# A message-passing layer on one core: from one column tile to two and a quarter, and from 384 row fetches in a body to 352

## The chip, the core and the metric

The kernel runs on one core of a Trainium2 chip. The metric is device time in microseconds (us), the median of several runs of the compiled program on the same inputs. One more execution was recorded by the hardware profiler; the rows quoted below come from it. The engines are TensorE (PE, matmuls and transposes), VectorE (DVE, elementwise), ScalarE (ACT, here almost only an issuer of transfers), GpSimd (POOL, the indirect gathers) and SyncE (SP, transfers).

## The reference

A graph layer over 12,500 nodes with 64 features and 212,500 edges, sorted by destination:

```python
h   = relu(layernorm(x))
msg = relu(concat([h[src], edge_attr], 1) @ W_pre + b_pre)   # 212500 x 128
z   = segment_sum(msg, dst) / max(deg, 1)
out = x + where(deg > 0, relu(z @ W_up + b_up) + h, h)
```

All in float32. `src` is random, so `h[src]` is a gather of 256-byte rows; `dst` is sorted, so the sum over edges falls into a moving window of nodes.

## The kernel before, in words

Edges are cut into 415 chunks of 512, four tiles of 128 edges each (`J = 4`; edge `4p + j` of a chunk sits on partition `p` of tile `j`). The first 15 chunks are unrolled, the other 400 come in 20 bodies of 20 chunks (`SC = 20`, the position in the body is `u`). Body 0 is unrolled; bodies 1 to 9 and 10 to 19 are two hardware loops on PE and DVE, with a short stretch of other work between the two (the tail of the edges, and two reductions that look for misplaced edges). POOL and ACT loop over bodies 1 to 19, SP over 2 to 19.

For chunk `n` each engine does this, in its own program order:

- SP (`load_next_edges`, line 325) loads the edge features into slot `n % 10` of the ring `comb`, once the transposes of the chunk that last used the slot are done (`turned`). So SP can be up to nine chunks ahead of PE.
- POOL (line 495) fetches `h[src]` for the chunk, one indirect gather for each tile of 128 edges. It may be just as far ahead.
- PE transposes the four tiles (line 655), counts degrees (696), sums the messages of the chunk before into a window (685), and multiplies by `W_pre` (661).
- DVE copies the transposed tiles out of PSUM (line 1010), makes the one-hot matrix of the next chunk (1003), adds the window of the chunk before to the accumulator (1031) and makes the message from the product (1016).

In two chunks of a body (`u` of 6 and 16) DVE stages 300 finished nodes for PE's projection (lines 703 and 704), and in two (`u` of 8 and 18) it finishes them (`finish`, line 1056 on).

POOL does not gather everything. In bodies 1 to 19 the fourth tile of four chunks is fetched otherwise:

- By rows, at `u` of 3, 10 and 17 (`ROW_U`). Each edge's row is one small transfer of 256 bytes whose address is read into a register first (`load_offsets`, line 302; `fetch_rows`, line 310). SP issues the first 56 of the 128 rows, spread over the chunks before in the parts of `row_parts`, ACT the other 72 (`fetch_tile`).
- By columns, at `u` of 18 (`COL_U`). DVE holds all transposed nodes in SBUF, two nodes to a column, and copies one column for each edge by a register (`load_places`, line 978, reads 8 of them; `copy_columns`, line 987, copies them), 8 columns in each of 16 chunks. `choose_half` (line 995) then clears the half that is the other node's, with a row that SP has broadcast (`load_halves`), and PE multiplies the result by `w_twice` (line 673), which is `W_pre`'s node part twice, one above the other. Such a tile needs no gather, and its node part is not transposed.

The order is set by program order on each engine and by the semaphores named here; there is no planner.

Of the kernel before, what the change touches and what calls it, by code (L numbers as in the profile page):

```python
# [5 lines left out]
def gnn_kernel(nc, x, src, dst, edge, W_pre, b_pre, W_up, b_up, out):  # L6
# [70 lines left out]
    assert all(len(at) * COL_PART == P and at[-1] < u for at, u in zip(COL_AT, COL_U))  # L77
    assert len({(U + u) % RING for u in ROW_U + COL_U} | {U - 1, RING - 1}) == ROW_TILES + COL_TILES + 2

# [48 lines left out]
    half_table = nc.dram_tensor("half_table", [BODIES, COL_TILES * P], f32)  # L128
# [3 lines left out]
    with ExitStack() as ctx:  # L132
# [3 lines left out]
        def sem(name):  # L136
            return ctx.enter_context(nc.semaphore(name))
# [50 lines left out]
        row_src = acc[0:BODIES, 1, ZERO_PAST:ZERO_PAST + (ROW_TILES + COL_TILES) * CHUNK].bitcast(i32).rearrange(  # L188
            "i (r e) -> i r e", r=ROW_TILES + COL_TILES)
# [3 lines left out]
        col, col_h, col_half = ([sb(f"{name}{c}", [P, P]) for c in range(COL_TILES)] for name in ("col", "col_h", "col_half"))  # L193
        w_twice = sb("w_twice", [P, F])

        col_off, own_half = sb("col_off", [BODIES, COL_TILES * P], i32), sb("own_half", [P, 1])
# [25 lines left out]
        src_f, src_p, src_k, src_h = (t[0:BODIES, 0:COL_TILES * P] for t in (  # L222
            more_res[0][:, :, :].rearrange("p s f -> p (s f)"), xh, upd, more_xh[0][:, :, :].rearrange("p s f -> p (s f)")))
# [42 lines left out]
        col_half_in, cols_copied, col_h_made = ([sem(f"{name}{c}") for c in range(COL_TILES)]  # L266
                                                for name in ("col_half_in", "cols_copied", "col_h_made"))
# [48 lines left out]
        def _(sp):  # L316
# [35 lines left out]
            for c, u in enumerate(COL_U):  # L352
                sp.dma_start(row_src[:, ROW_TILES + c, :], body_chunks[:, u, :]).then_inc(row_src_in, 16)
# [50 lines left out]
            def load_halves(i, c):  # L404

                if not isinstance(i, int) or i > 1:
                    sp.wait_ge(col_h_made[c], i - 1)
                    sp.sem_inc(col_loads_begun, 1)
                sp.dma_start(col_half[c][:, :], half_table[bass.ds(i, 1), c * P:(c + 1) * P].broadcast_to([P, P])
                             ).then_inc(col_half_in[c], 16)  # L410
# [806 lines left out]
```

## Time and profile before

| | |
|---|---|
| three runs | 2018.35 us median, 2015.36 to 2022.11 |
| profiled execution | 2019.84 us, of which the span of the trace is 2018.0 us |
| PE matmul | 1573.1 us busy, 78% |
| DVE | 1159.7 us busy, 57% |
| POOL | 1503.8 us busy, 75% |
| column copies (DVE) | 2432, 147 ns each in the page |
| row transfers | 4104 issued by ACT, 3192 by SP |
| gathers from `h_table` in the bodies (POOL) | 1524 |
| mean granted clock of TensorE | 0.782 of full speed |

Transfers that SP and ACT issue are not counted as busy time. A granted clock of 1.00 is 2.4 GHz, 0.50 is 1.2 GHz. A row of a timeline has the start and the length in us, and in brackets how long the engine had been idle and what ended it.

### The profile page before, as it was taken

The numbers are of one execution on the slowest core, as the hardware profiler recorded it, in microseconds if no ns is written. First come the engines' busy times: TensorE is split into PE (matmuls) and PEld (weight loads), VectorE is DVE, ScalarE is ACT, GpSimd is POOL, SyncE is SP. The second block draws the span as 40 slices with busy tenths as digits, with TensorE's granted clock in tenths as the row PEclk, the third lists the DMA queues.
The fourth block names the chain that finished last, engine by engine and source line by source line (L and its number), as shares of the span: only waits on it lengthen the run. The fifth ranks groups of instructions, "written<-read, shape, count | busy, mean of one in ns | idle before, by whom it ended". The sixth has DMA issues, their size and how long they took to land.

```text
span 2018.0 us, 53064 instructions
## 1 busy us (share of the span) xinstructions
PE 1573.1 (78%) x10747; PEld 1373.3 (68%) x10747; DVE 1159.7 (57%) x4635; ACT 65.3 (3%) x120; POOL 1503.8 (75%) x1593
## 2 busy tenths in 40 slices
PE   1789888888787888878878886868787877768678
PEld 0678777777676777767667675757676766667567
DVE  7456646565555556555557464646474655555556
ACT  6320000000000000000000000000000000000000
POOL 7777777777777777777777777777777777777773
PEclk9799767777777868687778687867786877787788
DMA  6333333323332323332333333232323332323231
GB/s 184 73 65 67 65 61 60 64 60 63 60 63 60 68 58 65 60 64 57 63 60 64 62 63 61 59 64 60 61 62 63 60 64 57 64 60 65 58 68 35
DMA packets 383115, 130.73 MB, mean 65 GB/s; under 512 B 353509, under 2 KB 356227, under 8 KB 382675
## 3 DMA queue, kind: packets, MB, share of 16 engines
q1 hardware_dynamic: 323830, 74.59, 17.5%
q0 software_dynamic: 50720, 52.01, 13.4%
q14 instruction: 340, 2.79, 0.5%
q10 hardware_dynamic: 8208, 1.07, 0.3%
q8 instruction: 17, 0.28, 0.1%
HBM read 121.08 MB, written 6.41 MB: 63 GB/s over the span
## 4 chain that ended last, share of the span: by engine, by line
SPq 62%; issue 18%; PE 11%; DVE 4%; POOL 1%; DMA 1%; ACTq 1%; ACT 1%; DVEq 0%; POOLq 0%
SPq L310 37%; SPq L302 11%; SPq L325 10%; PE bank L685 4%; PE bank L661 4%; POOL comb L495 1%; PE bank L655 1%; ACTq L310 1%; ACT nodes L560 1%; SPq L321 1%; SPq L396 1%; SPq L386 1%; PE bank L696 1%; SPq L387 1%; DMA h_part<-h_table 1%
## 5 line engine op out<-in xcount | busy, mean ns | idle before, releaser
L495 POOL DMA_INDIRECT comb<-h_table,src_idx x1524 | 1443.3, 947 | 466.3 <-issue 453.8
L685 PE MATMUL bank<-onehot,msg 128*128 128x64 f32 x3320 | 568.1, 326 | 23.9 <-DVE msg L1016 6.4
L661 PE MATMUL bank<-w_pre,comb_t 128*128 128x128 f32 x3168 | 561.4, 333 | 4.3 <-ACT comb_t L583 4.3
L685 PEld LDWEIGHTS bank<-onehot,msg 128*128 128x128 f32 x3320 | 504.4, 232 | 68.5 <-DVE msg L1016 42.2
L661 PEld LDWEIGHTS bank<-w_pre,comb_t 128*128 128x128 f32 x3168 | 498.9, 239 | 4.4 <-issue 4.4
L655 PE MATMUL bank<-ident,comb 128*128 128x128 f32 x1660 | 328.1, 333 | 201.8 <-DMA comb<-h_table,src_idx 97.9
L1010 DVE COPY comb_t<-bank 128x512 f32<-128x512 f32 x400 | 274.7, 687 | 298.4 <-PE bank L655 291.2
L1016 DVE TENSOR_TENSOR msg<-bank,b_neg 128x512 f32<-128x512 f32 x415 | 286.3, 690 | 225.0 <-PE bank L661 204.8
L655 PEld LDWEIGHTS bank<-ident,comb 128*128 128x128 f32 x1660 | 247.2, 174 | 225.4 <-issue 193.7
L696 PE MATMUL bank<-onehot,ones_half 128*1 128x64 bf16 x1660 | 129.1, 205 | 147.5 <-DVE onehot L1003 93.4
L696 PEld LDWEIGHTS bank<-onehot,ones_half 128*1 128x1 bf16 x1660 | 67.6, 86 | 245.5 <-issue 221.4
L1003 DVE TENSOR_TENSOR onehot<-bank,rel_cols 128x256 f32<-128x256 f32 x415 | 175.2, 422 | 101.9 <-issue 84.4
L987 DVE COPY col<-nodes 128x1 f32 x2432 | 221.2, 147 | 5.7 <-issue 4.7
L1031 DVE TENSOR_TENSOR acc<-acc,bank 128x128 f32 x415 | 119.5, 288 | 133.6 <-PE bank L685 122.5
L704 PE MATMUL bank<-b_last,sums 1*75 1x65 f32 x320 | 61.6, 277 | 0.0
L703 PE MATMUL bank<-w_up,sums 128*75 128x65 f32 x320 | 60.4, 276 | 0.1
L1056 DVE TENSOR_TENSOR xh<-x_part,h_part 75x256 f32<-75x256 f32 x40 | 16.8, 419 | 68.4 <-DMA h_part<-h_table 68.4
L495 POOL DMA_INDIRECT comb<-in_x_dram,first_idx x40 | 39.6, 990 | 13.8 <-issue 11.9
L703 PEld LDWEIGHTS bank<-w_up,sums 128*75 128x75 f32 x320 | 40.1, 166 | 11.2 <-DVE sums L1052 1.2
L704 PEld LDWEIGHTS bank<-b_last,sums 1*75 1x75 f32 x320 | 37.5, 159 | 12.9
L673 PE MATMUL bank<-w_twice,col_h 128*128 128x128 f32 x38 | 12.8, 433 | 42.7 <-DVE col_h L995 42.7
L673 PEld LDWEIGHTS bank<-w_twice,col_h 128*128 128x128 f32 x38 | 8.0, 261 | 46.7 <-DVE col_h L995 46.5
(134 smaller groups left out, 313.3 us busy)
## 6 DMA issues: line engine op xcount, KB each, us to landing
comb<-h_table ACTq DMA_DIRECT2D x4104, 0.2 KB
comb<-in_edge_attr_dram SPq DMA_DIRECT2D x415, 128.0 KB
comb<-h_table SPq DMA_DIRECT2D x3192, 0.2 KB
comb<-h_table,src_idx POOLq DMA_INDIRECT x1524
x_part<-in_x_dram SPq DMA_DIRECT2D x40, 75.0 KB
h_part<-h_table SPq DMA_DIRECT2D x40, 75.0 KB
out_dram<-res SPq DMA_DIRECT2D x40, 75.0 KB
nodes<-in_x_dram SPq DMA_DIRECT2D x3, 768.0 KB, 10.1
```

The source lines that it names most:

```text
L302: offsets = nc.values_load_multi_w_load_instructions(bass.at_runtime_partition(row_off[0:1, r, first:past], i), engines=[kind], min_val=0, ...
L310: eng.dma_start(comb[slot][p:p + 1, ROW_J, 0:D].bitcast(mybir.dt.uint8), h_bytes[bass.ds(offsets[p], D * 4)].rearrange("(a b) -> a b", a=1 ...
L325: sp.dma_start(comb[k][:, :, D:F], edge_chunks[bass.ds(n, 1), :, :, :].rearrange("c p j f -> (c p) j f")).then_inc(edge_in[k], 16)
L495: pool.indirect_dma_start(out=comb[k][:, j, 0:D], out_offset=None, in_=table[:, :], in_offset=bass.IndirectOffsetOnAxis(ap=index[:, j:j + ...
L655: last = pe.transpose(ps_t[k % 2][:, j * P:(j + 1) * P], comb[k][:, j, :], ident[:, :])
L661: last = pe.matmul(ps_m[k % 2][:, j * F:(j + 1) * F], comb_t[k % 2][:, j, :], w_pre[:, :], start=True, stop=True)
L685: last = pe.matmul(ps_w[k % 2][:, 0:WIN], msg[k % 2][:, j, :], onehot[k % U][:, j, :], start=(j == 0), stop=(j == J - 1))
L696: pe.matmul(ps_w[k % 2][0:1, WIN:2 * WIN], ones_half[:, :], upper[:, j, 1::2], start=(j == 0), stop=(j == J - 1))
L987: copied = dve.tensor_copy(col[c][:, e:e + 1], node_cols[:, bass.ds(place, 1)])
L1003: dve.tensor_tensor(onehot[k % U][:, :, :], ps_iota.unsqueeze(1).broadcast_to([P, J, WIN]), rel.unsqueeze(2).broadcast_to([P, J, WIN]), AL ...
L1010: dve.tensor_copy(comb_t[k % 2][:, :, :], ps_t[k % 2][:, :].rearrange("p (j e) -> p j e", j=J)).then_inc(evacuated, 1)
L1016: dve.tensor_tensor(msg[k % 2][:, :, :], ps_m[k % 2][:, :].rearrange("p (j f) -> p j f", j=J), b_neg[:, :].unsqueeze(1).broadcast_to([P, J ...
```

## The change

Five of a body's 80 tiles are now kept from POOL, in place of four, and the work of two of them shifts:

- `u` of 11 and 18 are whole column tiles; at 17 the tile is mixed: its edges 0 to 95 come by rows, 96 to 127 by columns. `u` of 3 and 10 stay whole row tiles.
- Of a row tile SP fetches 48 rows in place of 56, and ACT the rest, 80 in the whole tiles and 48 in the mixed one. A body has 144 rows from SP (168 before) and 208 from ACT (216 before).
- DVE copies 288 columns in a body in place of 128, 16 in each of the chunks 0 to 17: eight ahead of the message, as before, and eight behind it.
- The three halves rows are one broadcast of 288 columns, issued by SP at `u` of 12.
- Three chunks run `choose_half` and `multiply_cols` in place of one. In the mixed chunk PE multiplies the first 96 edges as usual.

```diff
     ROW_U = (3, 10, 17)
-    ROW_SP = 56
+    ROW_SP = 48
+    MIXED = 96
+    ROW_PAST = (P, P, MIXED)
-    ROW_BY_SP, ROW_BY_ACT = 16 * ROW_SP, 16 * (P - ROW_SP)
+    ROW_BY_SP, ROW_BY_ACT = 16 * ROW_SP, [16 * (past - ROW_SP) for past in ROW_PAST]
...
-    COL_U = (18,)
-    COL_AT = (range(2, 18),)
-    COL_AHEAD = (7,)
-    COL_TILES, COL_LOAD = len(COL_U), 8
-    COL_PART = P // len(COL_AT[0])
+    COL_U = (ROW_U[-1], 11, 18)
+    COL_LOAD = 8
+    COL_FIRST = (MIXED, 0, 0)
+    COL_SIZE = [P - first for first in COL_FIRST]
+    COL_TILES, COL_ALL = len(COL_U), sum(COL_SIZE)
+    COL_PARTS = {u: [] for u in range(SC)}
+    for c, chunks in enumerate(((15, 16), range(0, 8), (*range(8, 15), 17))):
+        for q in range(COL_SIZE[c] // COL_LOAD):
+            COL_PARTS[chunks[q // 2]].append((c, COL_FIRST[c] + COL_LOAD * q))
+    HALF_AHEAD = 12
...
-                        if u in COL_AHEAD and not first:
-                            load_halves(i, COL_AHEAD.index(u))
+                        if u == HALF_AHEAD and not first:
+                            load_halves(i)
...
-                for first in range(ROW_SP, P, ROW_LOAD):
-                    past = min(first + ROW_LOAD, P)
+                for first in range(ROW_SP, ROW_PAST[r], ROW_LOAD):
+                    past = min(first + ROW_LOAD, ROW_PAST[r])
...
-                o = ps_m[k % 2][:, ROW_J * F:J * F]
-                pe.matmul(o, comb_t[k % 2][D:F, ROW_J, :], w_pre[D:F, :], start=True, stop=False)
+                first = COL_FIRST[c]
+                if first:
+                    pe.matmul(ps_m[k % 2][0:first, ROW_J * F:J * F], comb_t[k % 2][:, ROW_J, 0:first], w_pre[:, :],
+                              start=True, stop=True)
+                o = ps_m[k % 2][first:P, ROW_J * F:J * F]
+                pe.matmul(o, comb_t[k % 2][D:F, ROW_J, first:P], w_pre[D:F, :], start=True, stop=False)
...
                     message(n, k)
-                    for part in range(1, COL_PART // COL_LOAD if with_cols else 0):
+                    for part in range(1, len(COL_PARTS[u]) if with_cols else 0):
                         copy_columns(load_places(i, u, part))
```

On DVE, between the message of one chunk and the next copy out of PSUM (`comb_t`), the program before has nothing. This is a place inside the first loop (of the eight copies only the first is shown, with the register instruction ahead of it):

```order
L1016 TENSOR_TENSOR msg<-bank,b_neg 128x512 [waits multiplied]
L1008 REGISTER_ALU
L1010 COPY comb_t<-bank 128x512 [waits multiplied,turned]
L978 REGISTER_ALU
L978 TENSOR_LOAD col_off
L1003 ISA
L1003 TENSOR_TENSOR onehot<-bank,rel_cols 128x256
L987 ISA
L987 COPY col<-nodes 128x1
```

In the changed program the same place reads as follows; again one of each eight copies is shown.

```order
L1035 TENSOR_TENSOR msg<-bank,b_neg 128x512 [waits multiplied]
L996 REGISTER_ALU
L996 TENSOR_LOAD col_off
L1005 ISA
L1005 COPY col<-nodes 128x1
...
L1027 REGISTER_ALU
L1029 COPY comb_t<-bank 128x512 [waits multiplied,turned]
L996 REGISTER_ALU
L996 TENSOR_LOAD col_off
L1022 ISA
L1022 TENSOR_TENSOR onehot<-bank,rel_cols 128x256
```

A load of eight registers and eight column copies have come in between the message and the copy out of PSUM; what stands behind that copy is as before.

On SP, this is the start of a second half of a body, `u` of 10 and 11, in the program before:

```order
L321 DMA src_idx<-in_src_dram 128x10x4
L325 ISA [waits turned]
L325 DMA comb<-in_edge_attr_dram 128x4x64
L302 REGISTER_ALU
L302 TENSOR_LOAD row_off
L310 DMA comb<-h_table 1x256 x8
L325 ISA [waits turned]
L325 DMA comb<-in_edge_attr_dram 128x4x64
L310 DMA comb<-h_table 1x256 x8
```

And the same in the changed program, up to `u` of 12:

```order
L333 DMA src_idx<-in_src_dram 128x10x4
L337 ISA [waits turned]
L337 DMA comb<-in_edge_attr_dram 128x4x64
L314 REGISTER_ALU
L314 TENSOR_LOAD row_off
L322 DMA comb<-h_table 1x256 x4
L337 ISA [waits turned]
L337 DMA comb<-in_edge_attr_dram 128x4x64
L322 DMA comb<-h_table 1x256 x8
...
L421 ISA [waits col_h_made2]
L421 DMA col_half<-half_table 128x288
```

Four of the eight rows at `u` of 10 are gone (and others like them, 24 in a body), two of the eight register loads of a body go with them, and the one broadcast of the halves stands behind the rows of `u` of 12.

## Rows read from the trace of the kernel before

**Rows 1.** The page: span, and the chain that ended last by engine and line.

```profile
span 2018.0 us, 53064 instructions
...
SPq 62%; issue 18%; PE 11%; DVE 4%; POOL 1%; DMA 1%; ACTq 1%; ACT 1%; DVEq 0%; POOLq 0%
```

**Rows 2.** Waits of SP's queue, 340 to 1986 us: who waited for whom, us in total, times, longest.

```profile
SPq L325 <- PE bank L655: 0.8, 1, 0.8
```

**Rows 3.** SP timeline: the first load of two bodies, eight rows, the last 32 rows.

```profile
440.30 0.41 SPq L321 DMA_DIRECT2D src_idx<-in_src_dram  x1
...
1504.84 0.41 SPq L321 DMA_DIRECT2D src_idx<-in_src_dram  x1
...
1508.46 2.57 SPq L310 DMA_DIRECT2D comb<-h_table  x8
...
1984.78 12.80 SPq L310 DMA_DIRECT2D comb<-h_table  x32
```

**Rows 4.** Register loads of line 302 by SP, 1405 to 1502 us: ns min/median/max.

```profile
L302 SPq TENSOR_LOAD <-row_off x8: 914/1838/2057, 1409.6 to 1488.5; - x8
```

**Rows 5.** Groups on POOL, 340 to 1986 us: busy, mean ns, idle before.

```profile
L495 POOL DMA_INDIRECT comb<-h_table,src_idx x1315 | 1245.2, 947 | 401.2 <-issue 391.2 <-PE bank L655 8.5 <-DMA src_idx<-in_src_dram 1.5
```

**Rows 6.** Windows, the same stretch: us, busy PE PEld DVE ACT POOL, granted clock, DMA.

```profile
340.00:1986.00 1646.00, 1301.41 (x8800) 1134.80 (x8798) 939.72 (x3799) 0.00 (x0) 1244.88 (x1315) 0.77 0.31 62
```

**Rows 7.** POOL timeline: the last gather.

```profile
1991.63 0.94 POOL L495 DMA_INDIRECT comb<-h_table,src_idx  x1 [0.30 <-issue]
```

**Rows 8.** ACT timeline: four rows.

```profile
1399.87 1.24 ACTq L310 DMA_DIRECT2D comb<-h_table  x4
```

**Rows 9.** DVE timeline: one chunk with a part of eight columns.

```profile
1404.30 0.69 DVE L1010 COPY comb_t<-bank 128x512 f32<-128x512 f32 x1 [0.16 <-PE bank L655]
...
1405.48 0.73 DVE L987 COPY col<-nodes 128x1 f32 x8
...
1406.79 0.69 DVE L1016 TENSOR_TENSOR msg<-bank,b_neg 128x512 f32<-128x512 f32 x1 [0.25 <-PE bank L661]
1407.40 0.68 DVE L1010 COPY comb_t<-bank 128x512 f32<-128x512 f32 x1
```

**Rows 10.** DVE register loads, 1400 to 1500 us: columns' places, windows' bases.

```profile
L978 DVEq TENSOR_LOAD <-col_off x18: 604/608/614, 1399.5 to 1499.4; - x18
...
L1021 DVEq TENSOR_LOAD <-base_ok x6: 345/351/541, 1410.1 to 1491.5; - x6
```

**Rows 11.** PE timeline: transposes of two chunks in a row, at 1.2 and at 2.4 GHz.

```profile
1426.50 1.11 PE L655 MATMUL bank<-ident,comb 128*128 128x128 f32 x4 [6.16 <-DMA comb<-h_table]
...
1431.42 1.02 PE L655 MATMUL bank<-ident,comb 128*128 128x128 f32 x4
...
1461.30 0.60 PE L655 MATMUL bank<-ident,comb 128*128 128x128 f32 x4
...
1464.13 0.60 PE L655 MATMUL bank<-ident,comb 128*128 128x128 f32 x4
```

**Rows 12.** DVE timeline: a finish, a choice of halves and its message, a loop's end.

```profile
1437.10 0.42 DVE L1056 TENSOR_TENSOR xh<-x_part,h_part 75x256 f32<-75x256 f32 x1 [3.43 <-DMA h_part<-h_table]
...
1438.75 0.28 DVE L1031 TENSOR_TENSOR acc<-acc,bank 128x128 f32 x1
1438.95 0.34 DVE L995 SCALAR_TENSOR_TENSOR col_h<-col_half,own_half,col 128x128 f32<-128x128 f32 x1
1440.18 0.69 DVE L1016 TENSOR_TENSOR msg<-bank,b_neg 128x512 f32<-128x512 f32 x1 [0.89 <-PE bank L673]
...
1448.35 0.42 DVE L1003 TENSOR_TENSOR onehot<-bank,rel_cols 128x256 f32<-128x256 f32 x1 [2.61 <-issue]
```

**Rows 13.** DVE timeline: two copies out of PSUM around the work between the loops, and the last one.

```profile
1052.50 0.69 DVE L1010 COPY comb_t<-bank 128x512 f32<-128x512 f32 x1 [0.16 <-PE bank L655]
...
1068.83 0.69 DVE L1010 COPY comb_t<-bank 128x512 f32<-128x512 f32 x1 [0.90 <-PE bank L655]
...
2007.50 0.68 DVE L1010 COPY comb_t<-bank 128x512 f32<-128x512 f32 x1
```

More of the change, by code:

```diff
@@ L67, in gnn_kernel @@
     assert len(SP_PARTS) == SC and all((U + u) % RING not in (U - 1, RING - 1) for u in ROW_U)
-    COL_U = (18,)
-    COL_AT = (range(2, 18),)
-    COL_AHEAD = (7,)
-    COL_TILES, COL_LOAD = len(COL_U), 8
-    COL_PART = P // len(COL_AT[0])
-    assert all(len(at) * COL_PART == P and at[-1] < u for at, u in zip(COL_AT, COL_U))
-    assert len({(U + u) % RING for u in ROW_U + COL_U} | {U - 1, RING - 1}) == ROW_TILES + COL_TILES + 2
+    COL_U = (ROW_U[-1], 11, 18)
[7 more added lines that the diff above has]
+            COL_PARTS[chunks[q // 2]].append((c, COL_FIRST[c] + COL_LOAD * q))
+        assert chunks[-1] < COL_U[c] and len(chunks) * 2 * COL_LOAD == COL_SIZE[c]
+    HALF_AHEAD = 12
+    assert len({(U + u) % RING for u in ROW_U + COL_U} | {U - 1, RING - 1}) == ROW_TILES + COL_TILES - 1 + 2
     NK = N // P
@@ L265, in gnn_kernel @@
         col_off_made, half_table_stored = sem("col_off_made"), sem("half_table_stored")
-        col_half_in, cols_copied, col_h_made = ([sem(f"{name}{c}") for c in range(COL_TILES)]
-                                                for name in ("col_half_in", "cols_copied", "col_h_made"))
+        col_half_in = sem("col_half_in")
+        cols_copied, col_h_made = ([sem(f"{name}{c}") for c in range(COL_TILES)] for name in ("cols_copied", "col_h_made"))
         nodes_turned, nodes_swapped, w_twice_made = sem("nodes_turned"), sem("nodes_swapped"), sem("w_twice_made")
@@ L351, in _ @@
             sp.dma_start(row_src[:, 0:ROW_TILES, :], row_chunks).then_inc(row_src_in, 16)
-            for c, u in enumerate(COL_U):
+            for c, u in enumerate(COL_U[1:]):
                 sp.dma_start(row_src[:, ROW_TILES + c, :], body_chunks[:, u, :]).then_inc(row_src_in, 16)
@@ L952, in columns_of_sources @@
                 whole = 1.5 * 2.0 ** 23
-                n, p, k, q = src_f, src_p, src_k, src_h
+                n, p, k, q = src_f, src_p, src_k, src_h[:, :]
                 dve.wait_ge(row_off_made, 2)
@@ L973, in load_places @@
             def load_places(i, u, part):
-                for c, at in enumerate(COL_AT):
-                    if u in at:
-                        first = COL_PART * (u - at[0]) + COL_LOAD * part
-                        places = nc.values_load_multi_w_load_instructions(
-                            bass.at_runtime_partition(col_off[0:1, c * P + first:c * P + first + COL_LOAD], i),
-                            engines=[mybir.EngineType.DVE], min_val=0, max_val=PAIRS_OF_ROWS * P - 1,
-                            skip_runtime_bounds_check_because="the sources are nodes")[1]
-                        return [(c, e, place) for e, place in zip(range(first, first + COL_LOAD), places)]
-                return []
+                if part >= len(COL_PARTS[u]):
+                    return []
+                c, first = COL_PARTS[u][part]
+                at = sum(COL_SIZE[:c]) + first - COL_FIRST[c]
+                places = nc.values_load_multi_w_load_instructions(
+                    bass.at_runtime_partition(col_off[0:1, at:at + COL_LOAD], i),
+                    engines=[mybir.EngineType.DVE], min_val=0, max_val=PAIRS_OF_ROWS * P - 1,
+                    skip_runtime_bounds_check_because="the sources are nodes")[1]
+                return [(c, e, place) for e, place in zip(range(first, first + COL_LOAD), places)]
             def copy_columns(columns):
                 for c, e, place in columns:
-                    copied = dve.tensor_copy(col[c][:, e:e + 1], node_cols[:, bass.ds(place, 1)])
+                    at = e - COL_FIRST[c]
+                    copied = dve.tensor_copy(col[c][:, at:at + 1], node_cols[:, bass.ds(place, 1)])
                     if e == P - 1:
@@ L991, in choose_half @@
             def choose_half(i, c):
-                dve.wait_ge(col_half_in[c], 16 * i)
+                dve.wait_ge(col_half_in, 16 * i)
                 dve.sem_inc(halves_begun, 1)
                 dve.wait_ge(cols_copied[c], i)
-                dve.scalar_tensor_tensor(out=col_h[c][:, :], in0=col_half[c][:, :], scalar=own_half[:, 0:1], in1=col[c][:, :],
-                                         op0=ALU.is_equal, op1=ALU.mult).then_inc(col_h_made[c], 1)
+                at = sum(COL_SIZE[:c])
+                dve.scalar_tensor_tensor(out=col_h[c][:, :], in0=col_half[:, at:at + COL_SIZE[c]], scalar=own_half[:, 0:1],
+                                         in1=col[c][:, :], op0=ALU.is_equal, op1=ALU.mult).then_inc(col_h_made[c], 1)
             def one_hot(n, k):
```

33 lines of the change are left out of this document (18 added, 15 removed).

## The prediction, as it was made

> **What bounds the kernel now.** I read the chain that ended last first, then the waits, then timelines of each engine in one body. The reader is to see in the chain that 62% of the span is SP's queue [rows 1]: not a compute engine, but the issuing of transfers. The waits of SP's queue say the same from the other side: between 340 and 1986 us SP waited 0.8 us in all [rows 2]. An engine that waits for nobody sets the pace, and its period can be read off: the same load, once in a body, starts at 440.30 and, eleven bodies later, at 1504.84 [rows 3]. That is 1064.5 / 11 = 96.8 us for a body.
>
> POOL is close behind. In the same stretch it ran 1315 gathers in 1245.2 us busy and 401.2 us idle, nearly all of it "issue", 8.5 us for PE [rows 5]: 1.252 us a gather, whatever the others do. 76 gathers make 95.2 us, so POOL also runs all the time, as it may be nine chunks ahead. Its last gather starts at 1991.63 [rows 7], and the last copy out of PSUM, for the same chunk, is at 2007.50 [rows 13]: PE and DVE are some 16 us behind POOL at the end, since they wait for SP's rows (line 310 issues its last 32 until 1997.6, rows 3).
>
> PE and DVE work as a pair. At 2.4 GHz two transposes follow each other after 1464.13 - 1461.30 = 2.83 us, at 1.2 GHz after 4.92 us [rows 11]. The mean granted clock is 0.77 [rows 6], so (1 - 0.77) / 0.5 = 46% of the time is spent at the lower level. In the mean a chunk has 4.84 us, so the pair has much slack today.
>
> **The change part by part, for one of 19 bodies.**
>
> SP: 24 rows fewer at 2.57 / 8 = 0.32 us [rows 3] are 7.7 us, and two register loads fewer at 1.84 us [rows 4] are 3.7 us. The body falls from 96.8 to 85.4 us. One broadcast stays one broadcast, 288 columns wide in place of 128. SP's nine chunks of lead come back, and with them the waits for its rows go.
>
> POOL: one gather fewer, 1.25 us. The body takes 75 x 1.252 = 93.9 us, and over 19 bodies 23.8 us. As SP drops to 85.4, POOL is late next.
>
> ACT: 208 rows at 1.24 / 4 = 0.31 us [rows 8] are 64.5 us; its eight register loads, if each costs what SP's do, 14.7 us; with a loop's end of about 3 us some 82 us. A whole tile takes it 80 x 0.31 + 3 x 1.84 = 30 us, with nine chunks, 42 us, from the freed slot to the use. It stays hidden, and if it were late, by the 2.5 us that eight more rows cost in a tile.
>
> PE: two more choices of halves, each a split last tile. That is under 1 us each, beside waits it has anyway; its price is in the DVE sum.
>
> DVE: here the change puts work on a path. Today a chunk with eight columns takes, from one copy out of PSUM to the next, 1407.40 - 1404.30 = 3.1 us, of it 0.25 waiting for PE [rows 9]: 2.85 us. The changed order has a register load and eight copies between the message and the next copy out of PSUM. Behind the copy out of PSUM stands PE's multiply, and behind that the next message, so this is on the pair's path when the clock is high. The load takes 0.61 us [rows 10] and can run under the message's 0.69 us; eight copies are 0.73 us [rows 9]. From below the part costs 0.73 us. From above, with nothing hidden and the copies spaced as their register instructions allow, 0.61 + 0.9 + 0.2 = 1.7 us. I take 1.05: copies of 0.73 and about 0.3 for what sticks out of the load and for handing over, as it is nearest to the two rows. As the register loads ahead of a copy are no longer issued early, the bases' load, one in four chunks, adds 0.54 / 4 = 0.15 us [rows 10]. A chunk at the high clock then takes 2.85 + 1.05 + 0.15 = 4.05 us.
>
> The body at the high clock: 18 x 4.05 = 72.9; two chunks without columns 5.7; two finishes of 1438.75 - 1437.10 = 1.65 us, 3.3; three choices, each about 1.0 more than no choice (1.23 us from choice to message, rows 12), 3.0; the loop's end, 2.61 idle and a one-hot matrix, 3.0 [rows 12]. Sum 88 us, under POOL's 93.9. At the low clock a chunk stays at 4.92, since PE's own chain is then longer than DVE's, and the body takes 98.4 and some 6.5 for the rest, 105 us. With a share s of the time at the low clock the pair's body is 1 / (s / 105 + (1 - s) / 88). It equals 93.9 at s = 0.39, and 95.1 at today's 0.46. I expect s to fall somewhat below today's, because the long waits for rows (6.16 us in one place, rows 11), behind which the low clock is seen, go with SP's lateness. So POOL sets the pace, by a narrow margin.
>
> The wait added on SP (for `col_h_made` of the body before, at `u` of 12) has edge loads queued behind it, but the choice it waits for is over when `turned` lets SP get there.
>
> Sum against the profiled execution: 2019.84 - 23.8 = 1996.0 us. The median of the runs lies 1.5 us below that execution, which gives 1994.5; I predict 1995 us. This leaves PE and DVE as far behind POOL at the end as they are now. If that lag goes too, up to 12 of the 16 us are to be had, and it would be 1983. I leave it in: the pair's slack is only a few us a body, and the stretch between the loops, where two copies out of PSUM are 1068.83 - 1052.50 = 16.3 us apart [rows 13], puts it behind again.
>
> At one place a rule speaks against the change. Gathers run at 947 ns in the mean over a stretch in which DVE copied columns 16 chunks in 20 [rows 5], and the last gather, far from them, takes 0.94 [rows 7]. The Trainium skill ("SBUF — State Buffer", "SBUF: two separate sides") says that float32 copies from SBUF to SBUF on VectorE lock GpSimd out of a port that it needs to write the descriptors of its gathers. By that rule 160 more copies would hold POOL up, and the sum would be the port rival's below. The trace so far does not agree: no lengthening is seen with 128 copies a body.
>
> **The rivals.**
>
> The pair sets the pace, slower than before. One mechanism: the part between message and copy out of PSUM costs nearer to its upper end, say 1.5 us. A chunk is then 4.5 us, the body at the high clock 96, and with today's share of 46% 1 / (0.46 / 105 + 0.54 / 96) = 100 us. Relative to POOL's pace that is 19 x 6.1 = 116 us more, 2111 at that extreme; with a part of 1.2 us the high-clock body is 90.7, the mean 1 / (0.46 / 105 + 0.54 / 90.7) = 96.8, 2.9 more than POOL's, and the time 1995 + 55 = 2050. It decides from 95.1 us a body on, where 19 x 1.2 = 23 us eat the gain. For it: PE's gaps within each chunk grow to a third, which is no help to the clock, and DVE has 20 more register loads in a body. Against it: the load's 0.61 us fit under the message's 0.69, and the copies were never slower than 0.73 by much.
>
> Pair and POOL in balance, no change. Part 1.05, share 0.46: 95.1 us, 1995 + 23 = 2018. For it: nothing but today's share of the clock. Against it: today's waits for rows, which go.
>
> POOL's pace and the lag drained: 1983. For it: SP's 85.4. Against it: what is said above of the slack.
>
> The port. If each added set of eight copies held a gather for its 0.73 us, 20 x 0.73 = 14.6 us a body come on top, 19 x 14.6 = 277 us: 2272. Against it rows 5.
>
> The halves come late: SP issues them at `u` of 12 and DVE needs them at 11. If SP's lead were under two chunks DVE would wait some 3 us a body, 2018 + 19 = about 2040 with the pair in balance. SP's 85.4 speaks against it.
>
> **How the numbers follow.** POOL's pace, with or without the lag, 1979 to 2009: 0.52. Balance, about 2018: 0.15. The pair slower, 2026 to 2110: 0.29. Port and late halves: 0.04. The range that leaves out 2 in 10 is 1979 to 2048; the likeliest case's own is 1979 to 2009. Under 0.3% (6 us) a measurement of this kernel can't tell from no change. Faster: 0.53 (with a little of the balance); within: 0.14; slower: 0.33.
>
> **What would show it.** SP's first load of a body at a period of POOL's, with waits of SP for the transposes back among its waits; POOL at 1.25 us a gather, 1505 gathers and its last start near 1968; DVE's two copies out of PSUM some 4.05 us apart at the high clock, and a granted clock not below 0.77. I am wrong if the gathers start to wait for PE (line 506 of the changed program), if those copies lie 4.3 or more apart, if the clock falls, or if gathers get longer than 0.95 us.

## The result: slower, 2079.2 us

The changed kernel takes 2079.2 us in the median of four runs (2072.97 to 2088.41) against 2017.7 us for the kernel before (2015.36 to 2022.11, four runs): a ratio of 1.0306, 95% interval 1.0255 to 1.0357. The forecast of 1995 us and its range, 1979 to 2048, both miss. The profiled execution is the slowest of the four, 2088.41 us.

The page of the changed kernel: the chain that ended last by engine and by line, gathers and column copies.

```profile
PE 40%; DVE 22%; DVEq 17%; issue 17%; ACTq 1%; ACT 1%; DMA 0%; SPq 0%
PE bank L672 14%; DVEq L996 13%; PE bank L701 12%; DVE col L1005 11%; PE bank L666 5%; DVE comb_t L1029 3%; PE bank L720 2%; PE bank L719 2%; PE bank L712 2%; PE bank L689 2%; DVE onehot L1022 1%; DVEq L1040 1%; DVEq L1005 1%; DVE msg L1035 1%; DVE acc L1050 1%
...
L506 POOL DMA_INDIRECT comb<-h_table,src_idx x1505 | 1424.6, 947 | 517.0 <-issue 444.6
...
L1005 DVE COPY col<-nodes 128x1 f32 x5472 | 583.4, 151 | 50.4 <-issue 31.0
```

SP's queue had 62% of the chain [rows 1] and has 0% now. PE and DVE with DVE's sequencer (`DVEq`) have 79%. Line 996 is the register load of the columns' places, line 1005 the copies: 13% and 11% of the chain. The gathers still take 947 ns each, as in [rows 5].

The waits of the changed kernel, 340 to 2050 us (who waited for whom, us in total, times, longest), and the window's busy times (the column 0.80 is the granted clock).

```profile
PE bank L672 <- DVE comb_t L1029: 110.4, 192, 1.1
...
POOL comb L506 <- PE bank L666: 49.3, 87, 4.4
...
SPq L337 <- PE bank L666: 206.7, 121, 12.0
...
340.00:2050.00 1710.00, 1389.86 (x9016) 1180.81 (x9017) 1295.45 (x6670) 0.00 (x0) 1231.06 (x1301) 0.80 0.30 60
```

SP waited 0.8 us before [rows 2] and waits 206.7 now, for the transposes; POOL waits for PE too. So everything that loads and gathers stands behind the pair of PE and DVE. PE waits 110.4 us for the copy out of PSUM.

DVE of the changed kernel (start, length, in brackets the idle time before and what ended it): the last copies out of PSUM of bodies 4 and 18, and the last of all; and POOL's last gather.

```profile
583.71 0.69 DVE L1029 COPY comb_t<-bank 128x512 f32<-128x512 f32 x1 [0.16 <-PE bank L666]
...
1969.49 0.69 DVE L1029 COPY comb_t<-bank 128x512 f32<-128x512 f32 x1 [0.16 <-PE bank L666]
...
2071.54 0.69 DVE L1029 COPY comb_t<-bank 128x512 f32<-128x512 f32 x1 [0.16 <-PE bank L666]
...
2024.56 0.94 POOL L506 DMA_INDIRECT comb<-h_table,src_idx  x1 [0.31 <-issue]
```

Fourteen bodies in 1969.49 - 583.71 = 1385.8 us are 99.0 us a body, the stretch between the loops included, where 93.9 was forecast. The last gather is at 2024.56, 33 us later than before [rows 7] where 24 earlier was forecast, and the last copy out of PSUM comes 47 us behind it, where it was 16 [rows 7, 13]. 57 and 31 us make 88; added to the sum of 1996 that is 2084 of the 2088.4 measured in that execution. The question of the experiments is why the pair needs 99 us a body and not 94.

High-clock chunks of the changed kernel, the first without and the second with the load of the windows' bases.

```profile
1440.60 0.69 DVE L1029 COPY comb_t<-bank 128x512 f32<-128x512 f32 x1
...
1442.77 0.68 DVE L1035 TENSOR_TENSOR msg<-bank,b_neg 128x512 f32<-128x512 f32 x1
1443.43 0.96 DVE L1005 COPY col<-nodes 128x1 f32 x8
1444.40 0.69 DVE L1029 COPY comb_t<-bank 128x512 f32<-128x512 f32 x1
...
1449.02 0.69 DVE L1029 COPY comb_t<-bank 128x512 f32<-128x512 f32 x1
```

From copy to copy it is 3.80 and 4.62 us. A plain chunk is as dear as forecast (4.05 with a quarter of the bases' load in it; here 3.80 + 0.8 / 4 = 4.0). So the plain chunk's price is not what was wrong. The end of a loop's turn is one place that stands out:

```profile
1467.38 0.69 DVE L1029 COPY comb_t<-bank 128x512 f32<-128x512 f32 x1 [0.16 <-PE bank L666]
1469.74 0.29 DVE L1050 TENSOR_TENSOR acc<-acc,bank 128x128 f32 x1 [1.67 <-PE bank L701]
1471.39 0.69 DVE L1035 TENSOR_TENSOR msg<-bank,b_neg 128x512 f32<-128x512 f32 x1 [1.36 <-PE bank L672]
1475.10 0.42 DVE L1022 TENSOR_TENSOR onehot<-bank,rel_cols 128x256 f32<-128x256 f32 x1 [3.01 <-issue]
1475.44 0.68 DVE L1029 COPY comb_t<-bank 128x512 f32<-128x512 f32 x1
1476.82 0.42 DVE L1022 TENSOR_TENSOR onehot<-bank,rel_cols 128x256 f32<-128x256 f32 x1 [0.70 <-issue]
...
1479.31 0.69 DVE L1035 TENSOR_TENSOR msg<-bank,b_neg 128x512 f32<-128x512 f32 x1 [1.07 <-PE bank L672]
...
1481.48 0.69 DVE L1029 COPY comb_t<-bank 128x512 f32<-128x512 f32 x1
```

The last chunk of the turn takes 8.06 us and the first of the next 6.04, 14.1 in all. The forecast's sum has 2.85 + 4.05 + 3.0 = 9.9 us for the two, but that is its sum for the high clock, and here the clock is the low one for most of the time: the granted clock is 0.66 from 1467.38 to 1475.44, and each of the two products of line 672 takes 2.02 us, where it takes 1.16 from 1482.22 on. With two of the forecast's low-clock chunks it is 2 x 4.92 + 3.0 = 12.8 us. So the turn's end is dearer than forecast, but by less than the 9.9 makes it look.

The other place is a chunk in which PE also projects finished nodes, at `u` of 6 (the second one is at 16). Copies on DVE, and the first and last of PE's projection between them:

```profile
1408.40 0.69 DVE L1029 COPY comb_t<-bank 128x512 f32<-128x512 f32 x1
...
1413.44 0.69 DVE L1029 COPY comb_t<-bank 128x512 f32<-128x512 f32 x1 [0.28 <-PE bank L666]
```

```profile
1410.55 0.35 PE L719 MATMUL bank<-w_up,sums 128*75 128x65 f32 x2 [0.24 <-DVE sums L1071]
...
1412.47 0.34 PE L720 MATMUL bank<-b_last,sums 1*75 1x65 f32 x2
```

PE's 16 small matmuls take 2.2 us, ahead of the next transposes, and the chunk takes 5.04 us at the high clock, where those at `u` of 2 and 10, which load the bases too, take 4.24. At `u` of 16 it is 4.61 against 3.81, and 7.44 where the clock is low (copies at 2052.02 and 2059.46). The forecast's sum has no term for this.

### The profile page after: what moved, and what is told of

Read it like the earlier page. It is cut to its first block, busy times and chain, and to the rows that moved or that the text cites. A ratio compares the mean times of both kernels' runs of the same rounds, so it can differ in the third digit from the quotient of the medians.

```text
span 2086.2 us, 58863 instructions
## 1 busy us (share of the span) xinstructions
PE 1658.9 (80%) x10861; PEld 1414.1 (68%) x10861; DVE 1535.9 (74%) x7714; ACT 65.3 (3%) x120; POOL 1484.7 (71%) x1574
## 4 chain that ended last, share of the span: by engine, by line
PE 40%; DVE 22%; DVEq 17%; issue 17%; ACTq 1%; ACT 1%; DMA 0%; SPq 0%
PE bank L672 14%; DVEq L996 13%; PE bank L701 12%; DVE col L1005 11%; PE bank L666 5%; DVE comb_t L1029 3%; PE bank L720 2%; PE bank L719 2%; PE bank L712 2%; PE bank L689 2%; DVE onehot L1022 1%; DVEq L1040 1%; DVEq L1005 1%; DVE msg L1035 1%; DVE acc L1050 1%
## 5 line engine op out<-in xcount | busy, mean ns | idle before, releaser
L506 POOL DMA_INDIRECT comb<-h_table,src_idx x1505 | 1424.6, 947 | 517.0 <-issue 444.6
L672 PE MATMUL bank<-w_pre,comb_t 128*128 128x128 f32 x2864 | 528.4, 342 | 123.2 <-DVE comb_t L1029 117.6
L1005 DVE COPY col<-nodes 128x1 f32 x5472 | 583.4, 151 | 50.4 <-issue 31.0
L672 PEld LDWEIGHTS bank<-w_pre,comb_t 128*128 128x128 f32 x2864 | 455.8, 242 | 154.5 <-DVE comb_t L1029 147.8
L666 PE MATMUL bank<-ident,comb 128*128 128x128 f32 x1660 | 332.9, 337 | 19.2 <-DVE comb L866 9.0
L666 PEld LDWEIGHTS bank<-ident,comb 128*128 128x128 f32 x1660 | 261.8, 179 | 28.2 <-issue 14.5
L680 PE MATMUL bank<-w_pre,comb_t 128*128 128x128 f32 x342 | 62.6, 329 | 14.3 <-DVE comb_t L1029 14.1
L680 PEld LDWEIGHTS bank<-w_pre,comb_t 128*128 128x128 f32 x342 | 52.3, 228 | 18.0 <-DVE comb_t L1029 17.9
L689 PE MATMUL bank<-w_twice,col_h 128*128 128x128 f32 (+1 forms) x114 | 35.0, 401 | 28.7 <-DVE col_h L1014 28.7
L689 PEld LDWEIGHTS bank<-w_twice,col_h 128*128 128x128 f32 (+1 forms) x114 | 18.9, 214 | 42.1 <-DVE col_h L1014 39.2
```

What stands on the lines that cost most here:

```text
L506: pool.indirect_dma_start(out=comb[k][:, j, 0:D], out_offset=None, in_=table[:, :], in_offset=bass.IndirectOffsetOnAxis(ap=index[:, j:j + ...
L666: last = pe.transpose(ps_t[k % 2][:, j * P:(j + 1) * P], comb[k][:, j, :], ident[:, :])
L672: last = pe.matmul(ps_m[k % 2][:, j * F:(j + 1) * F], comb_t[k % 2][:, j, :], w_pre[:, :], start=True, stop=True)
L1005: copied = dve.tensor_copy(col[c][:, at:at + 1], node_cols[:, bass.ds(place, 1)])
```

## The experiments

Twelve kernels ran. The first asks about the issuing engines, three take the second part of columns apart, one moves it, one changes the loop's turn, and the rest look for a better split.

**Fewer rows for SP in the kernel before.** Here SP fetches 48 rows of a tile and ACT 80; columns stay as they were.

```diff
-    ROW_SP = 56
+    ROW_SP = 48
```

> The kernel before with SP's share of a row tile cut from 56 rows to 48 and ACT's raised from 72 to 80; no more columns. Theory (SP's issuing set the pace before, at 96.8 us a body, POOL was next at 95.2): SP's body falls by 24 rows and two register loads to about 85.4, POOL's 76 gathers set the pace, SP waits for the transposes again, and the time is 1990 to 2003. Rival (ACT is too near its own limit: 240 rows at 0.31 us, nine register loads and a loop's end are about 94 us): ACT's rows come late and the time stays at 2012 or more. Rival (SP was never the bound, the pair of PE and DVE was): no change, 2018.

2113.53 us (2109.95 to 2115.84), ratio 1.045 (1.043 to 1.0469). The page's chain, SP's waits from 340 to 1986 us, and ACT's timeline:

```profile
ACTq 71%; issue 18%; PE 7%; DVE 3%; ACT 1%; DMA 0%; DVEq 0%; SPq 0%
...
SPq L325 <- PE bank L655: 189.3, 54, 10.3
...
1399.90 102.24 ACTq L310 DMA_DIRECT2D comb<-h_table  x244
```

SP was freed, as both sides held, and ACT took its place: 244 rows in 102.24 us are 0.42 us a row with their register loads and everything between, so 240 rows make 100.8 us a body. The expectation had 94 us for them: 0.31 us a row, from four rows in a run [rows 8], with nine loads and a loop's end on top, which is 0.39 us a row. For the changed kernel's 208 rows 0.42 makes 87 us where the forecast had 82; that is still under its pace, and ACT's queue has 1% of its chain. The issuing is thus not what holds the changed kernel, but it leaves no room to move rows about.

**Without the second part of columns.** The changed kernel without the load and the copies behind the message; half of the columns are not filled with their nodes but hold zeros, and the count that tells PE of a full tile comes one part earlier (both edits not shown).

```diff
-                    for part in range(1, len(COL_PARTS[u]) if with_cols else 0):
-                        copy_columns(load_places(i, u, part))
```

> The changed kernel without the second part of eight columns in each chunk (neither register load nor copies; the columns' second halves hold zeros, so half of each column tile is left out). Theory (the second part, between a message and the next copy out of PSUM, makes the pair of PE and DVE the bound): the pair falls back to 2.8 us a chunk at the high clock, POOL paces with 75 gathers, 93.9 us a body, and the time is 1980 to 1998. Rival (the three choices of halves, the later halves or the rows are what costs): 2050 or more.

1989.33 us, one run. **Its load alone** (the columns of that part are not copied; the same two edits besides):

```diff
-                        copy_columns(load_places(i, u, part))
+                        load_places(i, u, part)
```

> As the run without the second part, but with its register load kept; only the copies are left out. Theory (the load of 0.61 us runs under the message of 0.69): two copies out of PSUM still 2.8 to 3.0 us apart at the high clock, and 1980 to 2000. Rival (the load is exposed, since the sequencer can't pass it): 3.4 us apart, and 1985 to 2015.

1990.55 us, one run. **Its copies alone** (they take the first part's places again):

```diff
-                        copy_columns(load_places(i, u, part))
+                        copy_columns([(c, e + COL_LOAD, place) for c, e, place in columns])
```

> The changed kernel with the second part's eight copies but without its register load: they use the places of the first part again, so half of the columns are the wrong nodes. Theory (copies cost 0.7 to 0.95 us on the path, the load little): two copies out of PSUM 3.6 to 3.8 us apart at the high clock against 3.8 now, and 2045 to 2080. Rival (the load is what costs): 3.2 us apart and 1990 to 2020.

1995.59 us, one run. The chains of the three, in this order:

```profile
POOL 43%; PE 21%; issue 18%; DMA 5%; ACTq 5%; DVE 4%; SPq 2%; ACT 1%; POOLq 1%; DVEq 0%
```

```profile
POOL 58%; issue 20%; PE 13%; DMA 4%; DVE 3%; ACT 1%; POOLq 1%; DVEq 0%; SPq 0%
...
1156.28 0.68 DVE L1029 COPY comb_t<-bank 128x512 f32<-128x512 f32 x1
...
1159.11 0.68 DVE L1029 COPY comb_t<-bank 128x512 f32<-128x512 f32 x1
```

```profile
POOL 51%; PE 21%; issue 19%; DVE 5%; DMA 3%; ACT 1%; POOLq 1%; DVEq 0%; SPq 0%
...
1107.11 0.68 DVE L1029 COPY comb_t<-bank 128x512 f32<-128x512 f32 x1
...
1110.13 0.68 DVE L1029 COPY comb_t<-bank 128x512 f32<-128x512 f32 x1
```

Without the second part POOL sets the pace (43%, 58% and 51% of the chains; 1285 or 1286 gathers from 340 to 1950 us are 1.253 us each, 94 us a body), and the time is within 6 us of what the forecast had for that. So three choices of halves, the mixed tile, the one broadcast and the split of the rows cost nothing that shows as long as the second part of columns is away; it takes that part, load and copies together, to bring the loss. Each of the three ran once, but they lie 84 to 90 us under the changed kernel, whose own four runs spread over 15.

With the load alone the shortest chunk is 2.83 us, the same as PE's own 2.83 [rows 11]; with the copies alone 3.02; with both 3.8. The copies alone were expected at 2045 us or more and gave 1996. Load and copies each fit into what DVE has to spare in a chunk, and only together they don't: the shortest chunk grows by 0 with the first, by 0.2 with the second, by 1.0 with both. In a chunk that carries both, DVE issues 16 copies, each with a register instruction ahead, and two loads of 0.60, and waits for no other engine.

**Both parts ahead of the message.**

```diff
                     copy_columns(columns)
+                    for part in range(1, len(COL_PARTS[u]) if with_cols else 0):
+                        copy_columns(load_places(i, u, part))
                     add_window(n - 1, k - 1, bases[u])
```

> The changed kernel with both parts of a chunk ahead of the message, nothing between the message and the next copy out of PSUM; the same instructions otherwise. Theory (DVE's instruction issue is full in a chunk: two register loads of 0.61 us, 16 copies at 0.115 us and the rest add up to 3.8 us wherever they stand): within 15 us of the changed kernel's 2079, chunks still 3.8 us apart at the high clock. Rival (it is the place, on the path from message to copy, that costs): chunks 3.3 us or less and under 2050.

2118.58 us (2100.44 to 2123.73), ratio 1.0455 (1.0405 to 1.0506): slower than the changed kernel, by more than the theory allowed and the other way than the rival had it. PE's waits from 340 to 2050 us and DVE's timeline:

```profile
PE bank L712 <- DVE acc L1050: 184.6, 125, 3.4
...
1416.42 0.68 DVE L1029 COPY comb_t<-bank 128x512 f32<-128x512 f32 x1
...
1420.22 0.68 DVE L1029 COPY comb_t<-bank 128x512 f32<-128x512 f32 x1
...
1444.32 0.96 DVE L1005 COPY col<-nodes 128x1 f32 x8 [0.68 <-issue]
```

One half of the theory held: the shortest chunk with 16 copies takes 3.80 us, as in the changed kernel, though nothing stands any more between message and copy out of PSUM. So the 3.8 us are there whatever the order; they are no matter of the path from message to copy.

Between the two sets of copies nothing covers the register load, and DVE idles 0.68 us. Behind the message the same load runs under the message: in the changed kernel the eight copies follow it at once (1443.43, above). The addition of the window also comes later, and PE's count waits 184.6 us for it in place of 63.7. The granted clock of the profiled run is lower too, 0.77 in this window against 0.80. What each of these adds was not taken apart; as a whole, the place that the change chose is the better of the two.

**Two bodies in a turn of the loop.** PE and DVE go around 10 times in place of 19, with the same work.

```diff
-            with dve.Fori(MIDDLE, BODIES) as i:
-                body(i)
+            with dve.Fori(0, (BODIES - MIDDLE) // 2) as t:
+                body(2 * t + MIDDLE)
+                body(2 * t + MIDDLE + 1)
...
```

The same is done on PE, and in the first loop on both, where one body is left over and has a turn of its own.

> The changed kernel with two bodies in each turn of PE's and DVE's loops: 10 turns in place of 19, the same work in the same order. Theory (a turn's end, with the branch's 3.5 us and the low clock behind it, costs the pair some 4.4 us more than I counted, and the pair sets the pace): 9 turns fewer give back 35 to 50 us, 2030 to 2045 against 2079. Rival (the ends of turns cost only the branch's idle time, 3.0 us): 27 us, 2052. Rival (the chunks themselves are what is dearer): 2070 or more.

2043.55 us (2027.97 to 2056.47), ratio 1.0113 (1.0073 to 1.0154): as expected, 35.6 us less than the changed kernel, 4.0 for each of nine turns that are gone. Its six runs spread over 28 us, and the kernel before was 4 us slower beside it than beside the changed kernel, so by time alone the price of a turn is known to a microsecond or so, and the rival of 27 us (2052) is not far off. Its trace has both kinds of border between two bodies, and these tell more. The first with a turn, the second without; then granted clocks (third column from the end) of the last chunk without a turn, of a body with a turn and of one without:

```profile
575.74 0.69 DVE L1033 COPY comb_t<-bank 128x512 f32<-128x512 f32 x1 [0.16 <-PE bank L666]
...
583.49 0.42 DVE L1026 TENSOR_TENSOR onehot<-bank,rel_cols 128x256 f32<-128x256 f32 x1 [3.05 <-issue]
583.83 0.68 DVE L1033 COPY comb_t<-bank 128x512 f32<-128x512 f32 x1
...
590.33 0.69 DVE L1033 COPY comb_t<-bank 128x512 f32<-128x512 f32 x1
...
672.02 0.69 DVE L1033 COPY comb_t<-bank 128x512 f32<-128x512 f32 x1 [0.16 <-PE bank L666]
...
676.98 0.69 DVE L1033 COPY comb_t<-bank 128x512 f32<-128x512 f32 x1
...
681.44 0.69 DVE L1033 COPY comb_t<-bank 128x512 f32<-128x512 f32 x1
```

```profile
672.02:676.98 4.96, 4.83 (x24) 4.32 (x22) 1.92 (x5) 0.00 (x0) 3.73 (x5) 0.51 0.26 53
...
1247.00:1343.86 96.86, 77.24 (x523) 64.71 (x522) 73.97 (x384) 0.00 (x0) 73.36 (x78) 0.83 0.32 64
1343.86:1434.29 90.43, 72.86 (x524) 60.83 (x522) 73.38 (x384) 0.00 (x0) 68.14 (x74) 0.89 0.32 66
```

8.09 + 6.50 us with the turn, 4.96 + 4.46 without: 5.2 us between them, of which 3.05 are DVE's idle stretch. Not all of the 5.2 is the turn at an equal clock. The last chunk is at the low clock in both places (0.51 here; its 4.96 us are a low-clock chunk's 4.92 [rows 11]), but the first chunk of the next body has a granted clock of 0.67 behind the turn and of 1.00 without it. At a border without a turn where the clock stays low (copies at 1152.02, 1156.98 and 1163.10) the two chunks take 4.96 + 6.12; against that the turn adds 3.5 us, and 1.7 come from the clock that is still low behind it.

Whole bodies say the same. Put into the forecast's formula, their granted clocks give 93.1 us for the body with a turn, which took 96.86, and 91.3 for the one without, which took 90.43. Over seven bodies of each kind, away from the ends of the two loops, the bodies with a turn lie 3.5 us over the formula in the mean and those without 0.2 under it: 3.7 us for a turn at an equal clock (the one body that is a loop of its own, left out here, lies 5.0 under; with it the difference is 4.3). Not all turns were taken away; at 4.0 us each, the 19 would be 76 us, and 2079 - 76 = 2003 is about where POOL sets the pace. That last step is worked out and wasn't run.

**Two bodies in a turn in the kernel before**, as a control:

> The kernel before with nothing changed but two bodies in each turn of the loop of TensorE and VectorE. A control for what the turn's end costs: the same 36 us of the pair's time are taken away where SyncE's rows (96.8 us a body) and not the pair set the pace. Theory: little or no change, 2005 to 2022 us. Rival (the pair paces before too, and the turn's end is on its path): 1980 to 1995 us.

2028.92 us (2022.62 to 2034.82, ten runs), ratio 1.0032 (1.0015 to 1.005). Where SP sets the pace (57% of its chain) the turn's end is hidden and taking it away brings nothing. It came out a few us above the expectation; why, no run here tells.

**Fewer register loads on SP, in the kernel before.** Its 56 rows of a tile come with two loads of 28 registers, six a body in place of eight.

```diff
-            cuts = [first + 4 * (q * ((past - first) // 4) // (to - u)) for q in range(to - u + 1)]
+            steps = min(6, to - u)
+            cuts = [first + 4 * (min(q, steps) * ((past - first) // 4) // steps) for q in range(to - u + 1)]
...
```

> The kernel before with SP's 56 rows of a tile cut so that two register loads do for each (28 rows and 28), in place of three for two of the tiles: 6 loads in a body in place of 8, the same 168 rows, the same share for ACT. Theory (SP's issuing set the pace before at 96.8 us a body): SP's body is 96.8 - 2 x 1.84 = 93.1 us, POOL's 95.2 sets the pace, and the time is 1998 to 2011 against 2018 to 2023. Rival (SP's loads are hidden, or the pair or ACT is as near): no change.

2010.61 us (2006.94 to 2012.14), ratio 0.995 (0.993 to 0.9969), faster than both kernels by a little. Its chain, its loads of line 303 (ns min, median, max), its last gather and last copy out of PSUM:

```profile
SPq 29%; POOL 28%; issue 19%; PE 14%; DVE 5%; DMA 4%; ACT 1%; DVEq 1%; POOLq 0%
...
L303 SPq TENSOR_LOAD <-row_off x6: 2046/2068/2105, 1403.6 to 1481.4; - x6
...
1990.36 0.94 POOL L496 DMA_INDIRECT comb<-h_table,src_idx  x1 [0.30 <-issue]
...
1996.67 0.68 DVE L1011 COPY comb_t<-bank 128x512 f32<-128x512 f32 x1
```

A load of more registers takes longer. By the kernel's `row_parts` the eight loads before fetch 8 registers (two), 24 (four) and 28 (two), which are the 0.91, 1.84 and 2.06 us of [rows 4], 13.3 us in all; six loads of 28 are 12.4. So two loads fewer saved an estimated 0.9 us a body and not 3.7. The gain is at the end: the last gather is where it was [rows 7], and the pair is 6.3 us behind it in place of 15.9.

**Two whole column tiles and three whole row tiles**, no mixed one, with the loads cut as above: 256 columns, 168 rows by SP, 75 gathers.

```diff
-    ROW_SP = 48
-    MIXED = 96
-    ROW_PAST = (P, P, MIXED)
+    ROW_SP = 56
+    ROW_PAST = (P, P, P)
...
-    COL_U = (ROW_U[-1], 11, 18)
+    COL_U = (11, 18)
...
```

> Two whole column tiles (at 11 and 18) and three whole row tiles: the changed kernel without the mixed tile, with SP at 56 rows a tile in the two-load cut and ACT at 72. POOL has 75 gathers as in the changed kernel, SP 93.1 us, ACT what it had before, DVE 256 columns, that is four parts of eight and one choice of halves fewer. Theory (pair and POOL are the bounds): the pair falls from 98.8 us a body by 4 x 0.9 + 1.0 to about 94.2, near POOL's 93.9, and the time is 1990 to 2012. Rival (SP or ACT too near their limits): 2018 or more.

2026.65 us (2017.83 to 2038.34, ten runs), ratio 1.0035 (1.0013 to 1.0057). **With two bodies in a turn:**

> Two whole column tiles and no mixed tile (256 edges a body by columns), as in the run before this one of that split (2026.7 us), and besides two bodies in each turn of the loop of TensorE and VectorE: 10 turns in place of 19. Theory (the end of a loop turn costs the pair of TensorE and VectorE about 4 us, as 35.6 us over nine turns showed for the changed kernel): the pair falls from 95.7 to about 93.8 us a body, and SyncE's rows (168 a body, 96 us when it never waits) are then alone the bound, so the gain is capped by them: 1998 to 2012 us, SyncE's share of the chain well over TensorE's. Rival (pair and SyncE were not both at their limit, SyncE's 95.9 us already sets the pace): within 5 us of 2026. Second rival (the whole 36 us come back): 1985 to 1995 us.

2026.58 us (2020.24 to 2036.88, ten runs), ratio 1.0016 (1.0004 to 1.0028). **And with four rows of a body given from SP to ACT:**

```diff
-    ROW_SP = 56
+    ROW_SP = (56, 56, 52)
...
```

> The run above with four row-gathered edges of a body taken from SyncE and given to ScalarE (SyncE 164, ScalarE 220). Theory (SyncE is the bound of the run above at 0.42 us a row with its load): SyncE 94.3, ScalarE 220 x 0.42 = 92.5, GpSimd 75 gathers 93.9, the pair 93.8 us a body: four engines within 2 us of each other, 1990 to 2003 us, 5 to 25 us under the run above. Rival (the pair paces the run above): no change from it within 5 us. Rival (ScalarE, whose other work comes in between, is over 94 us a body): slower than the run above, over 2010.

2020.53 us (2004.45 to 2030.93, ten runs), ratio 0.9983 (0.9953 to 1.0014). The pages' chains, in this order:

```profile
PE 31%; DVE 20%; issue 18%; DVEq 14%; POOL 8%; SPq 7%; ACT 1%; DMA 1%; POOLq 0%
```

```profile
PE 36%; DVE 19%; issue 16%; DVEq 13%; SPq 12%; POOL 2%; DMA 1%; ACT 1%; POOLq 0%
```

```profile
PE 28%; ACTq 20%; issue 17%; DVE 14%; DVEq 10%; POOL 8%; DMA 1%; ACT 1%; POOLq 0%; SPq 0%
```

All three missed their theories. In the first two SP waits for PE's transposes for 7.1 and 10.3 us in some 1600, so it is at its limit at some 96 us a body. Taking nine turns from the pair gave nothing, which is the rival "within 5 us", though PE and DVE have two thirds of the chain in both. In the third SP is freed (30.3 us of waits) and 6 us come, with ACT in a fifth of the chain; the ten runs of the second and of the third overlap over most of their spread, so these 6 us are only just clear of it. With four engines within 2 us of each other, each chain is a mixture of them, and the sums of single engines that I went by put even the upper end of the time 15 us and more too low. What each of them costs the others there stays open.

**The same shift of four rows in the kernel before**, with its loads cut:

> The kernel before with SyncE's register load cut in two for each tile instead of eight loads a body, and four edges of a body moved from SyncE's rows to ScalarE's (164 and 220); columns stay at 248, gathers at 76 a body. Theory (before was bound by SyncE's rows, then by GpSimd's 76 gathers at 1.252 us = 95.2 us a body): SyncE 94.6, so GpSimd paces: 1998 to 2009 us, GpSimd with the largest share of the chain. Rival (ScalarE at 220 rows comes over 95 us a body): 2010 to 2040 us with ScalarE leading the chain.

2011.98 us (2008.34 to 2012.39), ratio 0.9947 (0.993 to 0.9963). POOL has 55% of its chain and ACT's queue is not in it: so ACT can carry 220 rows. It is as fast as the kernel with two loads, as POOL's 76 gathers a body end at the same time in both (1991.18 and 1990.36). With 76 gathers at POOL's 1.25 us each, the last copy out of PSUM can't come much sooner than it does. These two are the fastest of the kernels that do the whole work, half a per cent under the kernel before.

## Why the prediction was wrong, by its own steps

- **SP's rows bound the kernel before, POOL close behind.** Right. SP's freed time is what was forecast but for a rest: it waits 206.7 of 1710 us, so of 99 us it needs 87, against 85.4. The loads gave some 2.3 us and not 3.7: six loads of 24 registers at 1.83 us are 11.0 us, where the eight before were 13.3. The two fewer were priced at the median of 1.84, and it is the two shortest, of 0.91, that went.
- **POOL at 1.25 us a gather, 75 a body.** Right as a price: 947 ns each, 1505 of them. Wrong as the pace: POOL waits 49.3 us for PE's transposes.
- **The part behind the message, 1.05 us; the chunk, 4.05.** Right in size: 1.0 us, from 2.83 to 3.80, and 4.0. The mechanism is not the one written down, so the size is in part luck: with the load gone the same copies cost 0.2 us, and with both parts ahead of the message, off the path from message to copy, the shortest chunk is still 3.80. That DVE has no spare issue time left in such a chunk fits all four runs, but was not measured by itself.
- **The port.** With 160 more column copies in a body, 5472 in place of 2432, a gather takes 947 ns as before, and the rival of 2272 us is out. The Trainium skill ("SBUF — State Buffer", "SBUF: two separate sides") says that float32 copies from SBUF to SBUF on VectorE lock GpSimd out of the port for its descriptors. The trace doesn't agree that it costs anything for these copies, of one element a partition; wider ones were not tried.
- **The halves come late.** Not so: the kernel without the second part has the same halves at the same place and takes 1989 us.
- **The pair's body, 88 us at the high clock and 105 at the low one.** This is the step that failed. At the measured share of the low clock these give 94.1 us; measured are 99.0, of which 0.5 is the stretch between the loops. Body by body, each at its own granted clock, the fifteen bodies of the changed kernel away from that stretch lie 3.1 to 7.1 us over the formula, 4.5 in the mean. Two terms are known. One is the loop's end: I had read DVE's 2.61 us of idleness [rows 12] as almost the whole price, 3.0, and a turn costs 3.7 at an equal clock and 4.0 by time, with the clock that is still low behind it. The other is PE's projection at `u` of 6 and 16, which the sum leaves out without a reason: 0.8 us each at the high clock, 1.6 a body, and 2.5 each where the clock is low (7.44 against 4.92). The bodies without a turn show that the loop's end alone is not enough: they have none of its 3.0 us, and still take what the formula says with the 3.0 in it. So something beside the turn is missing, and it is more than the projection's 1.6 us: 4.5 less 0.7 for the turn and 1.6 leaves 2.2 us, of which the dearer projection at the low clock is a part. The rest is not taken apart. Nor was the 6.5 us "for the rest" in the low-clock body added up from its items, which make 9.3 in the high-clock one.
- **The clock.** s was expected below today's 0.46 and was (1 - 0.80) / 0.5 = 0.40. With s = 0.40 the forecast's formula gives 94.1 us, a hair over POOL's 93.9; so the clock did what was hoped, and the bodies of 88 and 105 us were too short.
- **The rivals.** "The pair sets the pace, slower" is what happened, with 0.29. Its sign and place (from 95.1 us a body on) hold, but its price was argued through a dearer part, which was as cheap as forecast. The 99 us came by way of the loop's end and the projection, on top of a plain chunk that had left no room for them.
- **The lag at the end** was kept at 16 us. With the pair late it is 47, 31 of the 88 us.

A margin of 6 us between two bodies of 88 and 94 us rested on a sum of five terms; one of them was read from one instruction's idle time, and a sixth was missing. The same sum, made for the kernel before and laid beside its copies out of PSUM position by position, would have shown the projection: at `u` of 6 a high-clock chunk takes 4.87 us there, right behind one of 2.84 (copies at 1464.94, 1467.78 and 1472.65).

## What to carry to other kernels

Where two engines work hand in hand in a hardware loop, price the end of a turn from the last stage of one turn to the second stage of the next, and not by the idle time on one engine; and compare it with a border without a turn at the same clock, since a chunk at the low clock is 2 us dearer by itself. Here that made 3.7 us and not 3, every body. Go through a body position by position: a piece of work that is hidden as long as another engine sets the pace (here PE's projection) comes back as a term when the pair does. When work is moved onto engines that "have slack", compare the new sum with the pace of the engine that is to be next: within a margin of a few per cent, small terms that are each hidden today can decide which engine it is. An issuing engine's price for each small transfer has to be taken over a whole body (0.42 us with its register loads), not put together from a few that stand together and the loads (0.39).

## What the runs showed of the hardware

- Eight column copies and one register load of 0.60 us on DVE cost 0.2 and 0.0 us of a chunk when one of them is added, and 1.0 us when both are; the 3.8 us of such a chunk are the same whether they stand behind the message or ahead of it.
- A register load under a message of 0.69 us costs DVE no idle time; the same load between two sets of copies idles DVE for 0.68 us.
- Eight copies take 0.73 us in one place of a chunk and 0.96 in another (1442.91 and 1444.32 in the run with both parts ahead of the message); why, no run tells.
- SP's register load takes 0.91 us for 8 registers, 1.83 for 24 and 2.07 for 28: its time grows with what it fetches.
- An end of a loop's turn leaves DVE idle for 3.0 us, and costs the pair of engines 3.7 us at an equal granted clock and 4.0 by time.
- The same eight matmuls of line 672 take 2.02 us at a granted clock of 0.50 and 1.11 to 1.16 at 1.00, and two transposes follow each other after 4.92 us and 2.83 [rows 11].
